# Attention with two heads per unit: dividing by the softmax sums at the accumulator instead of on the probabilities

**Profiler page.** The page is one execution under the profiler, slowest core; times in us unless marked ns, Lnnn a source line. Parts: engine busy times, 40 slices in busy tenths (PEclk is TensorE's granted clock), DMA queues, the critical chain, the costliest instruction groups (busy, mean ns, idle before and its releaser), DMA issues.

```text
span 649.9 us, 11207 instructions
## 1 busy us (share of the span) xinstructions
PE 623.6 (96%) x3704; PEld 549.0 (84%) x3704; DVE 484.6 (75%) x906; ACT 421.2 (65%) x956; POOL 478.3 (74%) x396
## 2 busy tenths in 40 slices
PE   6899999999999999999999999999999999999986
PEld 6577888898989888898988989889888988889875
DVE  6668587886887768786778868877787867787665
ACT  4856786666767667666766667676666667666631
POOL 3585879777896868868697778968788686975642
PEclk9999999999999999999999999999999999999989
DMA  7320101002010111101111020100211000000001
GB/s 259 138 97 1 58 26 66 33 1 66 18 66 32 34 49 66 33 2 50 33 66 33 2 66 17 66 33 5 79 52 46 1 2 18 1 0 2 1 1 66
DMA packets 23192, 27.31 MB, mean 42 GB/s; under 512 B 1888, under 2 KB 16736, under 8 KB 23136
## 3 DMA queue, kind: packets, MB, share of 16 engines
q1 hardware_dynamic: 23136, 26.60, 12.1%
HBM read 25.55 MB, written 1.05 MB: 41 GB/s over the span
## 4 chain that ended last, share of the span: by engine, by line
PE 79%; DVE 8%; issue 5%; ACT 4%; POOL 1%; DMA 1%; SPq 0%; POOLq 0%; DVEq 0%; ACTq 0%
PE part_ps L519 12%; PE h_ps L615 12%; PE h_ps L617 11%; PE h_ps L616 11%; PE y_ps L642 6%; PE wo_ps L586 6%; PE h_ps L642 6%; PE o_ps L573 6%; PE s_ps L534 2%; PE s_ps L533 2%; PE s_ps L532 2%; PE pt_ps L559 2%; DVE unit_sb L1118 1%; DVE rot L1059 1%; DVE acc L1136 1%
## 5 line engine op out<-in xcount | busy, mean ns | idle before, releaser
L1118 DVE SCALAR_TENSOR_TENSOR unit_sb<-unit_sb,h_ps 128x512 f32<-128x512 f32 x128 | 87.6, 684 | 98.6 <-ACT unit_sb L833 98.6
L1272 POOL TENSOR_TENSOR h_lo<-unit_sb,h_hi 128x512 fp32r<-128x512 f32 x64 | 90.9, 1420 | 45.0 <-ACT h_hi L840 45.0
L840 ACT CAST h_hi<-unit_sb 128x512 fp32r<-128x512 f32 x128 | 79.7, 622 | 55.9 <-DVE unit_sb L1118 54.4
L615 PE MATMUL h_ps<-h_hi,w_hi 128*128 128x512 f32 x256 | 101.2, 396 | 2.5 <-POOL w_lo L1224 2.5
L1264 POOL TENSOR_TENSOR pt_lo<-pt,pt_hi 128x512 fp32r<-128x512 f32 (+1 forms) x62 | 79.7, 1285 | 30.2 <-ACT pt_hi L812 30.2
L803 ACT ACTIVATE st<-st,low 128x128 f32<-128x128 f32 x128 | 50.4, 396 | 78.4 <-DVE low L1049 78.4
L616 PE MATMUL h_ps<-h_lo,w_hi 128*128 128x512 f32 x256 | 100.2, 391 | 0.0
L617 PE MATMUL h_ps<-h_hi,w_lo 128*128 128x512 f32 x256 | 100.1, 391 | 0.0
L833 ACT ACTIVATE unit_sb<-h_ps 128x512 f32<-128x512 f32 x128 | 76.1, 595 | 36.5 <-PE h_ps L617 34.9
L1224 POOL TENSOR_TENSOR w_lo<-w_raw,w_hi 128x512 fp32r<-128x512 f32 x64 | 92.5, 1460 | 1.4 <-ACT w_hi L722 0.9
L1239 POOL TENSOR_TENSOR rot_sin<-swapped,sin_sb 128x512 f32<-128x512 f32 x48 | 62.7, 1307 | 39.5 <-ACT swapped L769 39.5
(11 more groups left out here) (157 smaller groups left out, 1909.0 us busy)
## 6 DMA issues: line engine op xcount, KB each, us to landing
w_raw<-in_L_ffn_w SPq DMA_DIRECT2D x16, 512.0 KB, 3.3
w_raw<-in_L_ffn_w SPq DMA_DIRECT2D x8, 1024.0 KB, 4.9
wa_raw<-in_L_attn_W_pack SPq DMA_DIRECT2D x16, 128.0 KB, 2.4
wa_raw<-in_L_attn_W_pack SPq DMA_DIRECT2D x8, 256.0 KB, 2.6
wo_raw<-in_L_attn_W_o SPq DMA_DIRECT2D x8, 256.0 KB, 2.6
acc<-in_L_attn_hidden SPq DMA_DIRECT2D x4, 256.0 KB, 3.4
out<-acc SPq DMA_DIRECT2D x8, 128.0 KB, 1.8
cos_sb<-in_cos SPq DMA_DIRECT2D x1, 512.0 KB, 5.6
```

Of the source, the lines that this page charges most:

```text
L615: nc.tensor.matmul(o, w_hi[:, k, cols], x_hi[:, k, toks], start=k == 0, stop=False)
L840: nc.scalar.copy(halves_of(layer)[0][:, c, :], unit_sb[:, c % 2, :]).then_inc(hhi_done, 1)
L1118: nc.vector.scalar_tensor_tensor(unit_sb[:, c % 2, :], unit_sb[:, c % 2, :], 1.0, h_ps[c % 2][:, :], ALU.add, ALU.mult).then_inc(silu_done, 1)
L1272: nc.gpsimd.tensor_tensor(lo[:, c, :], unit_sb[:, c % 2, :], hi[:, c, :].bitcast(F32), ALU.subtract).then_inc(hlo_done[0], 1)
```

**Old kernel.**

- median of 3 runs: 653.35 us (652.69 to 654.77)
- the profiled execution's own time: 652.58 us
- its span: 649.9 us
- TensorE matmuls busy: 623.6 us (96%)
- VectorE busy: 484.6 us (75%)
- GpSimd busy: 478.3 us (74%)
- ScalarE busy: 421.2 us (65%)
- mean granted TensorE clock: 0.997

**Reference program.**

```python
qkv = hidden @ W_pack                      # q: 16 heads, k and v: 8 heads
q, k = _rope(q, cos, sin), _rope(k, cos, sin)
k, v = _causal_conv2(k, conv_k), _causal_conv2(v, conv_v)
...
probs = jax.nn.softmax(scores, axis=-1)
out = jnp.einsum('bhqk,bkhd->bqhd', probs, v).reshape(b, s, NH * HD)
return out @ W_o
```

**Patch.** The probabilities stay unnormalised: the transposes follow the exponentials. TensorE projects each of the two heads into its own 256 columns of the PSUM bank. VectorE adds each half to `acc` scaled by that head's reciprocal sum, in two operations, one before `low_out` and one behind it. The reciprocals are kept for eight units instead of four.

```diff
-        recip = sb("recip", [P, 4, 2])
+        recip = sb("recip", [P, TILES, 2])
...
             def transpose_probs(g, i, u):
 
-                wait(pe, norm_done, u + 1)
+                wait(pe, exp_done, u + 1)
...
-                terms = [(a, b, h) for h in range(GROUP)
-                         for a, b in ((ot_hi, wo_hi), (ot_hi, wo_lo), (ot_lo, wo_hi))]
-                for n, (a, b, h) in enumerate(terms):
-                    last = nc.tensor.matmul(wo_ps[:, 0:HIDDEN], a[:, i % 2, h * P:(h + 1) * P], b[:, h, :],
-                                            start=n == 0, stop=n == len(terms) - 1)
+                terms = ((ot_hi, wo_hi), (ot_hi, wo_lo), (ot_lo, wo_hi))
+                for h in range(GROUP):
+                    for n, (a, b) in enumerate(terms):
+                        last = nc.tensor.matmul(wo_ps[:, h * HIDDEN:(h + 1) * HIDDEN], a[:, i % 2, h * P:(h + 1) * P],
+                                                b[:, h, :], start=n == 0, stop=n == len(terms) - 1)
...
-                nc.vector.tensor_tensor(acc[:, j, :], acc[:, j, :], wo_ps[:, 0:HIDDEN], ALU.add).then_inc(acc_done, 1)
+                wait(dve, recip_done, u + 1)
+                nc.vector.scalar_tensor_tensor(acc[:, j, :], wo_ps[:, 0:HIDDEN], recip[:, j, 0:1], acc[:, j, :],
+                                               ALU.mult, ALU.add).then_inc(half_added, 1)
+
+            def add_other_head(j, u):
+
+                wait(dve, half_added, u + 1)
+                nc.vector.scalar_tensor_tensor(acc[:, j, :], wo_ps[:, HIDDEN:2 * HIDDEN], recip[:, j, 1:2], acc[:, j, :],
+                                               ALU.mult, ALU.add).then_inc(acc_done, 1)
...
                 wait(dve, exp_done, u + 1)
-                nc.vector.reciprocal(recip[:, i % 4, :], total[:, i % 4, :]).then_inc(recip_done, 1)
+                wait(dve, acc_done, u - TILES + 1)
+                nc.vector.reciprocal(recip[:, i, :], total[:, i % 4, :]).then_inc(recip_done, 1)
...
                     add_out(g, i, i3, u3)
                 if unit_exists(u1):
                     low_out(i1, u1)
+                if unit_exists(u3):
+                    add_other_head(i3, u3)
...
-            def normalise(i, u):
-                wait(pool, recip_done, u + 1)
-                s = st[:, i % 4, :].rearrange("p (h c) -> p h c", h=GROUP)
-                r = recip[:, i % 4, :].unsqueeze(2).to_broadcast([P, GROUP, P])
-                nc.gpsimd.tensor_tensor(s, s, r, ALU.mult).then_inc(norm_done, 1)
...
                 even = [unit for unit in hidden_units(g, i) if unit[4] % 2 == 0]
-                for unit in even[:1]:
-                    low_unit(unit)
-                _, i2, u2 = unit_at(g, i, 2)
-                if unit_exists(u2):
-                    normalise(i2, u2)
-                for unit in even[1:]:
+                for unit in even:
                     low_unit(unit)
```

More of the change, by code:

```diff
@@ L248, in block_kernel @@
         low_done, exp_done, taps_scaled = sem("low_done"), sem("exp_done"), sem("taps_scaled")
-        recip_done, norm_done = sem("recip_done"), sem("norm_done")
+        recip_done, half_added = sem("recip_done"), sem("half_added")
         pt_mm, unfolded, pthi_done, ptlo_done = sem("pt_mm"), sem("unfolded"), sem("pthi_done"), sem("ptlo_done")
```

**Effect.** Slower: a run takes 0.56% more time than it did.

The kernel became slower: 656.58 us median of 18 runs (655.25 to 659.09) against 653.27 us (651.04 to 655.92), ratio 1.0056 with a 95% interval of 1.0042 to 1.0069. By that ratio it is 3.7 us, between 2.7 and 4.5; the two medians differ by 3.3 us. Part of the spread among executions goes with TensorE's granted clock (1 stands for its level of 2.4 GHz throughout, 0.5 for its level of 1.2 GHz): at a mean of 0.991 the median span was 651.4 us in five executions of the kernel before, timed beside the experiments, and 654.9 us in seven of the changed one, so the clock does not make the difference. The profiled execution took 656.42 us with a span of 654.5 us.

A forecast was written before the change was run, and what follows sets the result against it. TensorE was taken to bound the kernel, busy 623.6 us of 649.9. Longer cosine waits of 5 to 7 us, an even end and a part swallowed by slack made 4.5 us on top of 653.35: 657.8 us, range 652 to 663.

The forecast's parts named there:

- main term: Middle of the run: added VectorE work ahead of the cosine lengthens TensorE's waits, 8 x 0.65 to 8 x 0.85, some 5 to 7 us.
- GpSimd's normalisation is worth nearly nothing in the middle: Mid-run: removing 64 normalisations, 46.0 us of GpSimd work, gains nearly nothing, since the transposes come two steps after.
- The additions delay the cosine by 0.45 us and lengthen TensorE's wait from 0.8 to 1.25 us: First place per eight-step group, VectorE unbroken from convolution to cosine: 0.45 us slip, wait from 0.8 to 1.25 us.
- A second place per group begins to wait, 0.2 us or more: Second step change per group, cosine taken as just in time: about 0.45 us slip, wait from nothing to 0.2 or more.
- The end of the run comes out about even: End of the run: one addition more (0.4 us) against the normalisation gone from the softmax's chain, roughly even.
- TensorE's projection, 384 matmuls as before, stays out of the sum: Output projection on TensorE: the same 384 matmuls, six per unit, so no time was counted for it.
- Some slack swallows a part: Whole run: some slack takes up part of the added waiting, so 4.5 us in all was counted.
- The way to the other side: Keys' convolution meets GpSimd less, takes 0.75 us in both places; 0.8 us waits vanish, about 648 us; chance of faster 0.1.

**Why the prediction was right, and where it was wrong.**

The main cause is shown: the two scaled additions on VectorE cost the time. With the normalisation put back beside them the kernel was still 0.58% slower than before (656.17 us); with the normalisation removed alone it was not (653.62 us, ratio 0.9999); and with the second addition moved behind the multiplication by the cosine the loss was within noise (654.14 us, ratio 1.0008, 0.9989 to 1.0026). TensorE waits, before each projection of a part of q, k or v, for VectorE's multiplication of the part before by the cosine (below: the cosine); what counts in the middle of the run is the place of the addition in VectorE's order, ahead of that result.

The measured 656.58 us, against 653.27 us before, lay within the range of 652 to 663, 1.2 us from the 657.8 us forecast. The direction and its main term were right; that the total came so close is partly luck, as the steps show:

- **GpSimd's normalisation is worth nearly nothing in the middle: right.** With it removed alone, the waits for the cosine between 60 and 600 us went from 6.3 to 6.2 us.
- **The additions delay the cosine by 0.45 us and lengthen TensorE's wait from 0.8 to 1.25 us: right, a little small.** Counted from the start of the keys' convolution, from which VectorE runs without a break to the cosine, the cosine came 0.45 us later. The wait went from 0.84 to 1.36 us, since TensorE also arrived 0.07 us earlier, and the nine waits of the run went from 7.1 to 10.7 us in sum. Eight such places were counted; seven lie in the middle of the run, and seven times 0.52 us happens to be as much as eight times 0.45 us.
- **A second place per group begins to wait, 0.2 us or more: wrong.** It was called just in time from VectorE's rows alone; TensorE's rows show that the cosine ended there at 295.35 and was needed at 296.33 us. The slack of 0.98 us shrank to 0.52 us and no wait came. The waits fall once per group, 76.32 us apart, not twice. This step held 1.6 us or more of the forecast.
- **The end of the run comes out about even: wrong.** It became 1.93 us longer, 21.69 instead of 19.76 us from one of the last transposes to the end of the last addition. Removing the normalisation alone gave nothing back there (19.77 us). The changed kernel lost 0.47 us up to the last reciprocal, 0.88 us from there to the last unit's additions and 0.58 us in these themselves.
- **TensorE's projection, 384 matmuls as before, stays out of the sum: right in number, wrong in time.** In the changed kernel their medians are 4 to 6 ns shorter (276 instead of 282 ns in one of three kinds), and the stretch between two waits took 75.22 instead of 75.48 us: 0.26 us a group given back, 1.8 us over seven groups. Of the 0.26 us the projection makes 0.15 us and the hidden units' matmuls with the low halves 0.08 us.
- **Some slack swallows a part: right as an amount, but not as it was meant.** The place that waits swallowed nothing; what came back was the shorter stretch between the waits.

So the sum of the trace is 3.6 us of longer waits, less 1.8 us, plus 1.9 us at the end: 3.7 us, which is what the timed runs show (2.7 to 4.5 us). Two missed terms, one too many and one too few, nearly cancelled in the 4.5 us that were forecast. The two profiled executions lie further apart, 4.9 us at the last addition (4.6 us in the span), because 1.2 us of difference lie ahead of the first wait, at 28 us, before any of the additions. There the granted clock was 0.65 from 10 to 15 us and 0.67 from 15 to 20 us in the changed kernel, and 1.00 in the kernel before; TensorE had been busy for 3.03 us from 5 to 10 us, against 4.57 us. It is not the additions' doing: kernels without them were granted no more there, 0.60 and 0.50 with the normalisation removed alone, 0.60 and 0.72 with each head's own columns alone.

The way to the other side was that without the normalisations GpSimd would no longer slow the keys' convolution, the waits would vanish and the kernel would take 648 us. It did not come true: ahead of the cosine that TensorE waits for, the convolution still takes 1.59 us. GpSimd's timelines show why. Before:

```profile
248.88 5.95 POOL L1224 TENSOR_TENSOR w_lo<-w_raw,w_hi 128x512 fp32r<-128x512 f32 x4
254.79 1.06 POOL L1258 TENSOR_TENSOR st<-st,recip 128x256 f32<-128x256 f32 x1
```

After:

```profile
250.70 5.94 POOL L1235 TENSOR_TENSOR w_lo<-w_raw,w_hi 128x512 fp32r<-128x512 f32 x4
256.76 1.58 POOL L1250 TENSOR_TENSOR rot_sin<-swapped,sin_sb 128x512 f32<-128x512 f32 x1
```

In the changed kernel the convolution starts at 255.59 us, 1.05 us before four splits of weights end at 256.64; it ends at 257.18, some 0.5 us after them. In the kernel before it started 1.05 us before the end of the same splits too, at 253.78, and also took 1.59 us; the normalisation came behind them, at 254.79, so its removal does not free the convolution. The Trainium skill, page "SBUF — State Buffer", section "SBUF: two separate sides", says that VectorE, in an operation with two SBUF inputs, and GpSimd take a shared port pair as an exclusive lock for a whole instruction. The trace agrees, with 1.59 us here and 0.75 us for the same convolution at 293.82 us, and with the new additions, which have one input in PSUM and stayed at 473 and 474 ns on the mean.

**What to carry to other kernels.**

Work taken off an engine that the bottleneck did not wait for gained nothing here; what the engine that receives it had next in order decided the price, so put the received operation behind whatever the bottleneck waits for next, as long as it frees its buffer in time. Read the slack of a place on both sides of the wait, when the result is ready and when the waiting engine asks for it, before a delay is priced there. Look at the end of the run by itself: additions that the middle hides can stand on the last chain there (1.93 us here), and moving one later can hold the bank that the next matmuls need.

**What was not expected of the hardware.**

- One of the three kinds of the projection's 128x256 matmuls had a median of 276 ns in the four kernels with the two scaled additions, and 282 ns in the three with the plain one, whether each head had its own columns or not. The attention's matmuls just ahead of them kept 281 ns. What shortens them was not settled. The same four kernels have the longer buffer of reciprocals, and the program allocates it ahead of `ot_hi` and `ot_lo`, which the projection reads; that these then lie elsewhere in SBUF is a rival which no run separates from the additions.
- VectorE's busy time rose by 14.1 us where its added instructions make 34.3 (30.3 + 30.3 - 26.3). The difference is mostly the low halves of the hidden units, 1220 ns on the mean before and 990 ns after, 14.7 us over 64; the groups of instructions rose by 18.5 us in sum, and the rest is overlap of neighbouring instructions, which an engine's busy time counts once. It is not the freed GpSimd: with the normalisation removed alone they took 1221 ns, and with the additions and the normalisation together 991 ns. It goes with the additions ahead of them. The trace of one place shows how: behind the cosine, the subtraction started at 210.01 us before the change, 1.02 us before the end of GpSimd's instruction then running (211.03), and took 1.56 us; in the changed kernel it started at 212.36 us, 0.57 us before that end (212.93), and took 1.11 us. It ended 0.54 us behind GpSimd's instruction both times, so the later start shortened it by as much as the additions had delayed it. That this holds at every place, and what it is worth in time, was not tried.
